# Splitting a run of four score products: a value product placed between the second and the third pair of heads, in a cross-attention and feed-forward kernel

## The chip, the cores and the metric

The kernel runs on all 8 cores of one Trainium2 chip. Every core computes four of the 32 batch elements by itself; nothing is exchanged between cores. The metric is device time in microseconds of the slowest core, from one launch. Before the change it is 232.58 us (median of three runs, 232.54 to 232.88).

## What is computed

The reference, cut to what matters, for 32 elements with 112 query rows, 375 context rows, width 256, 16 heads of 64 and a hidden width of 1024:

```python
lat = layernorm(_layernorm(x), ln_l_w, ln_l_b)
ctx = layernorm(context, ln_c_w, ln_c_b)
q = heads(lat @ Wq)
k, v = heads(split(ctx @ Wkv))
attn = softmax(clip(einsum('bhnd,bhsd->bhns', q, k) * D ** -0.5, -11, 11))
x = x + heads_joined(einsum('bhns,bhsd->bhnd', attn, v)) @ Wo + bo
n = _layernorm(x)
h = silu(n @ w1.T * s1) * (n @ w2.T * s2)
h = gelu(h @ h1.T * t1)
h = gelu(h @ h2.T * t2)
out = x + h @ w3.T * s3
```

## The kernel before

Each core holds its four elements (e = 0 to 3) in SBUF. The 16 heads of an element are taken as 8 pairs, so a core has 32 pairs, numbered g. Attention runs in 8 steps (`GROUPS`, t = 0 to 7) of four pairs each, two steps for one element. A projection is done in three passes with operands split into a high and a low part (`in_three`), to keep float32 accuracy with the faster matmul format.

TensorE works through one fixed order of units, written in `group(t)`. In a step t from 1 to 6 it is: the softmax sums of the step before (`sum_rows`, line 691), its products with the values (`pv`, line 704), the scores of four pairs (`qk`, line 679), three value products for 128 context rows by 512 columns each (`project_v`, six matmuls each, line 595), four key products (`project_k`, line 595), and in some steps an output projection or transposes. Step 0 has no value products of its own (they stand ahead of it) and step 7 has a small extra product before them.

A score product `qk(g)` is 12 matmul calls (24 records in the trace) on quarters of the array, 64 rows by 64 columns; its results fill two PSUM banks. The scores have three such slots of two banks in turn (`SLOTS = 3`), so `qk(g)` must wait until the exponential of pair g-3 has read its slot.

All other units of a step share a ring of two PSUM banks, taken in turn in the order of the list `users_of_group` (S sums, P products, V values, K keys):

```python
RINGS, SLOTS = 2, 3
RING = [u for u in USERS if u[0] in "KVQSP" and u not in PROLOGUE]
```

A step has nine of these units. From it follow the waits of `open_unit` in steps 1 to 6: the first value product waits until VectorE has taken the reciprocal of the sums (S); the second, until VectorE has normalised the products (P, `norm_o`); the third, until ScalarE has copied the first value product out of its bank; the first key product, until ScalarE has copied the second value product.

ScalarE and VectorE each have one queue in a written order. ScalarE's for one step, cut to what bears on the change:

```python
for g in PAIRS_OF[t]:
    exp(g)
if t:
    head_of_o(t - 1)
for unit in values_of(t):
    empty_v(*unit)
for unit in keys_of(t):
    empty_k(*unit)
```

`exp` (line 993) waits for the scores of its pair, `head_of_o` (line 960) rounds the normalised products of the step before, `empty_v` (line 950) copies a value product out of PSUM and `empty_k` (line 946) a key product. VectorE's order in a step is: reciprocal (line 1198) and normalisation (line 1207) of the step before, in odd steps the split of the next context (lines 1137, 1139), the clip of the four pairs (line 1180), their partial sums (lines 1190, 1193), and smaller work.

Of the kernel before, what the change touches and what calls it, by code (L numbers as in the profile page):

```python
# [65 lines left out]
GROUPS = E * PAIRS // GROUP  # L66
LAST_PAIRS = 2
PAIRS_OF = [list(range(GROUP * t, GROUP * (t + 1))) for t in range(GROUPS)]
# [21 lines left out]
def keys_of(t):  # L90

    e, half = divmod(t + 1, 2)
    return [(e, GROUP * half + n) for n in range(FIRST_KEYS - GROUP if t == 0 else 0, GROUP)] if t + 1 < GROUPS else []


def queries_of(t):
    return list(range(GROUP, PAIRS)) if t == 0 else []


def values_of(t):  # L100

    e, half = divmod(t, 2)
    return [(e,) + hc for hc in (V_HIGH if half else V_LOW)] if t else []


def output_of(t):

    return [t // 2 - 1] if t and t % 2 == 0 else []


def turns(t):

    return [t // 2 + 1] if t % 2 == 0 and t // 2 + 1 < E else []


def rows_of(t):

    return [ROWS_AT[t]] if t in ROWS_AT else []
# [46 lines left out]
def slot_bank(g, n):  # L165

    return RINGS + 2 * (g % SLOTS) + n
# [114 lines left out]
def program(nc, io, out):  # L282
    ff_copy = nc.dram_tensor("ff_copy", [P, FF_COLS], F32, kind="Internal").ap()
    with ExitStack() as ctx:
# [161 lines left out]
        def wait_emptied(eng, unit, engine):  # L446
            eng.wait_ge(emptied[engine], count(engine, unit))
# [12 lines left out]
        with nc.Block() as block:  # L460
# [114 lines left out]
            def _(pe):  # L575
# [5 lines left out]
                def open_banks(user):  # L581

                    for b in banks_of(user):
                        before = user_before(user, b)
                        if before is not None:
                            wait_emptied(pe, before, frees(before))

                def open_unit(unit):
                    open_banks(unit)
                    return bank(unit)  # L590

                def in_three(out, terms, start=True, stop=True):
                    passes = [(a, b) for sh, sl, mh, ml in terms for a, b in ((sh, mh), (sh, ml), (sl, mh))]
                    for n, (a, b) in enumerate(passes):
                        last = nc.tensor.matmul(out, a, b, start=start and n == 0, stop=stop and n == len(passes) - 1)  # L595
                    return last
# [20 lines left out]
                def project_k(e, pairs):  # L617

                    spaces = [open_unit(("K", e, m)) for m in pairs]
                    for k in range(KC):  # L620
                        if 0 in pairs:

                            wait_emptied(pe, ("X", e, k), "D")
                        for m, ps in zip(pairs, spaces):
                            w = slice(m * P, (m + 1) * P)
                            last = in_three(ps[:, 0:SKE], [(wkv_hi[:, k, w], wkv_lo[:, k, w],
                                                            ctxT_hi[e % 2][:, k, 0:SKE], ctxT_lo[e % 2][:, k, 0:SKE])],
                                            start=k == 0, stop=k == KC - 1)
                            if k == KC - 1:
                                last.then_inc(unit_ready, 1)  # L630
# [18 lines left out]
                def project_v(e, half, c):  # L649
                    w = slice(INNER + half * 512, INNER + (half + 1) * 512)  # L650
                    ps = open_unit(("V", e, half, c))
                    s = slice(c * SP_, (c + 1) * SP_)
                    in_three(ps[0:SP_, :], [(ctxT_hi[e % 2][:, k, s], ctxT_lo[e % 2][:, k, s], wkv_hi[:, k, w], wkv_lo[:, k, w])
                                            for k in range(KC)]).then_inc(unit_ready, 1)

                def project_q(*ms):
                    spaces = [open_unit(("Q", m)) for m in ms]
                    for k in range(KC):
                        if 0 in ms:

                            pe.wait_ge(x_split, k + 1)
                        for m, ps in zip(ms, spaces):
                            w = slice(m * P, (m + 1) * P)
                            last = in_three(ps[:, 0:ROWS], [(wq_hi[:, k, w], wq_lo[:, k, w], xT_hi[:, k, :], xT_lo[:, k, :])],
                                            start=k == 0, stop=k == KC - 1)
                            if k == KC - 1:
                                last.then_inc(unit_ready, 1)

                def qk(g):
                    e, m = divmod(g, PAIRS)  # L670
                    wait_emptied(pe, ("K", e, m), "A")
                    if e == 0:
                        wait_emptied(pe, ("Q", m), "A")
                    open_banks(("QK", g))
                    for c in range(SC):
                        for first in (0, HALF):
                            for h in range(2):
                                rows = slice(h * D, (h + 1) * D)
                                last = nc.tensor.matmul(banks[first:first + HALF, slot_bank(g, h), c * NQ:(c + 1) * NQ],  # L679
                                                        keys[rows, m, c * SP_ + first:c * SP_ + first + HALF],  # L680
                                                        q_full[rows, m, e * NQ:(e + 1) * NQ], start=True, stop=True)
                                if c == SC - 1:
                                    last.then_inc(scores_ready, 1)

                def sum_rows(t):

                    ps = open_unit(("S", t))
                    for n, g in enumerate(SUMMED_OF[t]):
                        pe.wait_ge(chunks_summed, g + 1)
                        for h in range(2):  # L690
                            last = nc.tensor.matmul(ps[h * D:(h + 1) * D, n * NQ:(n + 1) * NQ], ones[0:SP_, :],  # L691
                                                    sums[:, g % SUMS, h, :], start=True, stop=True)
                    last.then_inc(unit_ready, 1)

                def pv(t):
                    e, half = divmod(t, 2)
                    ps = open_unit(("P", t))
                    for hc in V_HIGH if half else V_LOW:
                        wait_emptied(pe, ("V", e) + hc, "A")
                    for n, g in enumerate(SUMMED_OF[t]):  # L700
                        pe.wait_ge(clipped, g + 1)
                        for c in range(SC):
                            for h in range(2):
                                last = nc.tensor.matmul(ps[h * D:(h + 1) * D, n * NQ:(n + 1) * NQ], v[0:KEYS_IN[c], c, 2 * (g % PAIRS) + h, :],  # L704
                                                        probs[0:KEYS_IN[c], g % PROBS, h, c, :], start=c == 0, stop=c == SC - 1)
                    last.then_inc(unit_ready, 1)
# [43 lines left out]
                def sum_low_bits(i):  # L750

                    ps = open_unit(("Z", 0)) if i == 0 else open_ff(("Z", i))
                    pe.wait_ge(low_ready, i + 1)
                    nc.tensor.matmul(ps[0:1, 0:1], low_seen[:, i:i + 1], ones[:, 0:1], start=True, stop=True).then_inc(unit_ready, 1)
# [15 lines left out]
                def group(t):  # L770
                    if t:
                        sum_rows(t - 1)
                        pv(t - 1)
                    for g in PAIRS_OF[t]:
                        qk(g)
                    if t == 1:
                        pe.wait_ge(tails["VH"], 1)
                    if t == GROUPS - 1:
                        sum_low_bits(0)
                    for unit in values_of(t):  # L780
                        project_v(*unit)
                    for unit in keys_of(t):
                        if t == 0:
                            pe.wait_ge(tails["K%d" % (unit[1] // 2)], 1)
                        project_k(unit[0], (unit[1],))
                    for m in queries_of(t):
                        pe.wait_ge(wq_cuts[m // 2], 1)
                        project_q(m)
                    for e in output_of(t):
                        project_o(e)  # L790
                    for e in turns(t):
                        transpose_ctx(e)
                    for e in rows_of(t):
                        transpose_rows(e)
# [675 lines left out]
```

## Time and profile before

| | |
|---|---|
| Time, median of 3 runs | 232.58 us (232.54 to 232.88) |
| The profiled execution's own time | 232.39 us |
| Its span on the slowest core (core 0) | 230.3 us; the others 227.8 to 230.1 us |
| TensorE matmuls busy | 222.9 us (97%) |
| TensorE weight loads busy | 205.4 us (89%) |
| VectorE busy | 158.4 us (69%) |
| ScalarE busy | 110.2 us (48%) |
| GpSimd busy | 10.9 us (5%) |
| Mean granted TensorE clock, core 0 | 0.997 of full speed |

The span is the time from the first to the last instruction of a core; the run's own time is 2.1 us more. PE is TensorE's matmul part, PEld its weight loads, DVE VectorE, ACT ScalarE and POOL GpSimd. A busy time of PE counts overlapping matmuls once, and the end of a matmul is modelled, its start is recorded.

### The profile page before, as it was taken

How to read it: one execution, taken by the hardware profiler on the slowest of the kernel's cores; microseconds unless marked ns; L12 is line 12 of the kernel's file. 1: busy time of each engine (PE TensorE's matmuls, PEld its weight loads, DVE VectorE, ACT ScalarE, POOL GpSimd, SP SyncE). 2: the span in 40 equal slices, each digit the busy share in tenths (PEclk: the TensorE clock that was granted, in tenths of full speed). 3: DMA queues.
4: the chain of work that ended last, by engine and by line, in shares of the span. 5: the costliest groups of instructions: out<-in, count | busy, mean ns of one | idle time of the engine just before them, and what ended most of it. 6: DMA issues, size and time to landing. Idle time of an engine off the chain costs nothing.

```text
span 230.3 us, 5482 instructions; the slowest of 8 cores (227.8 to 230.3 us)
## 1 busy us (share of the span) xinstructions
PE 222.9 (97%) x2270; PEld 205.4 (89%) x2270; DVE 158.4 (69%) x359; ACT 110.2 (48%) x197; POOL 10.9 (5%) x46
## 2 busy tenths in 40 slices
PE   7999999999999999999999999999999999999990
PEld 7888899899899898998998997999999989999990
DVE  3999688998907998539978089957999731333242
ACT  2568686643524626487496686129551121212200
POOL 1000600005000050000000000000000000000000
PEclk9999999999999999999999999999999999999998
DMA  6999876766746787766767100999000000000002
GB/s 129 248 352 284 255 158 160 143 144 142 139 108 210 231 230 242 202 212 141 167 141 165 66 3 4 269 276 336 37 0 0 0 3 0 0 0 0 3 21 64
DMA packets 13098, 30.42 MB, mean 132 GB/s; under 512 B 1424, under 2 KB 2960, under 8 KB 12816
## 3 DMA queue, kind: packets, MB, share of 16 engines
q1 hardware_dynamic: 12672, 29.68, 47.9%
q8 instruction: 20, 0.33, 0.6%
q10 hardware_dynamic: 400, 0.36, 0.5%
q14 instruction: 6, 0.05, 0.1%
HBM read 29.58 MB, written 11.99 MB: 181 GB/s over the span
## 4 chain that ended last, share of the span: by engine, by line
PE 91%; DVE 6%; issue 1%; ACT 0%; POOL 0%; POOLq 0%; DVEq 0%; ACTq 0%
PE banks L595 35%; PE banks L802 28%; PE banks L679 9%; PE banks L704 8%; PE banks L868 3%; PE banks L691 3%; PE banks L579 3%; PE banks L603 1%; DVE wkv_lo L1301 1%; DVE x_n L1173 1%; DVE x_stats L1161 1%; PE banks L723 1%; PE banks L714 1%; PE banks L746 0%; DVE ctxT_lo L1155 0%
## 5 line engine op out<-in xcount | busy, mean ns | idle before, releaser
L1098 ACT ACTIVATE full<-banks,smalls 128x448 f32<-128x448 f32 x16 | 9.9, 635 | 39.3 <-PE banks L802 39.3
L993 ACT ACTIVATE probs<-banks 128x672 f32<-128x672 f32 x32 | 20.9, 736 | 14.2 <-PE banks L679 14.1
L1198 DVE RECIPROCAL rden<-banks 128x448 f32<-128x448 f32 (+1 forms) x8 | 22.3, 2782 | 3.2 <-PE banks L691 3.2
L802 PE MATMUL banks<-b_lo,h 128*128 128x448 f32 x64 | 23.4, 365 | 0.0
L802 PE MATMUL banks<-b_hi,h 128*128 128x448 f32 x64 | 23.4, 365 | 0.0
L802 PE MATMUL banks<-a_hi,ff_early 128*128 128x448 f32 x64 | 23.3, 364 | 0.0
L802 PE MATMUL banks<-a_lo,ff_early 128*128 128x448 f32 x64 | 23.2, 362 | 0.0
L946 ACT COPY keys<-banks 128x375 f32<-128x375 f32 x32 | 15.0, 472 | 15.5 <-PE banks L595 15.5
L679 PE MATMUL banks<-q_full,keys 64*64 64x112 f32 x768 | 21.3, 260 | 0.0
L950 ACT COPY v<-banks 128x512 f32<-128x512 f32 x24 | 14.1, 588 | 13.7 <-PE banks L595 13.7
L679 PEld LDWEIGHTS banks<-q_full,keys 64*64 64x64 f32 x768 | 18.9, 133 | 2.0 <-issue 0.6
L595 PE MATMUL banks<-ctxT_hi,wkv_hi 128*128 128x376 f32 x60 | 20.4, 340 | 0.1
L595 PE MATMUL banks<-ctxT_hi,wkv_lo 128*128 128x376 f32 x60 | 20.1, 335 | 0.0
L595 PE MATMUL banks<-ctxT_lo,wkv_hi 128*128 128x376 f32 x60 | 20.1, 335 | 0.0
L595 PE MATMUL banks<-wkv_hi,ctxT_hi 128*128 128x512 f32 x48 | 19.5, 407 | 0.0
L595 PE MATMUL banks<-wkv_lo,ctxT_hi 128*128 128x512 f32 x48 | 18.7, 390 | 0.0
L704 PE MATMUL banks<-probs,v 128*64 128x112 f32 x360 | 18.7, 259 | 0.0
L595 PE MATMUL banks<-wkv_hi,ctxT_lo 128*128 128x512 f32 x48 | 18.7, 390 | 0.0
L1180 DVE TENSOR_SCALAR probs<-probs 128x672 f32<-128x672 f32 x32 | 15.5, 508 | 4.2 <-ACT probs L993 2.8
L704 PEld LDWEIGHTS banks<-probs,v 128*64 128x64 f32 x360 | 17.7, 136 | 0.0
L1409 DVE CAST a_hi<-full 128x448 fp32r<-128x448 f32 x8 | 3.1, 394 | 17.6 <-ACT full L1098 17.6
L1245 DVE TENSOR_TENSOR x<-banks,x 112x256 f32<-112x256 f32 x4 | 1.7, 424 | 18.4 <-PE banks L595 18.4
(166 smaller groups left out, 491.9 us busy)
## 6 DMA issues: line engine op xcount, KB each, us to landing
ff_copy<-in_ff_dram SPq DMA_DIRECT2D x44, 256.0 KB, 5.3
ff_early<-ff_copy SPq DMA_DIRECT2D x12, 512.0 KB, 4.7
h<-ff_copy SPq DMA_DIRECT2D x8, 512.0 KB, 9.5
ctx_in<-in_ctx_dram SPq DMA_DIRECT2D x3, 384.0 KB, 14.0
raw_q<-in_wq_dram SPq DMA_DIRECT2D x4, 256.0 KB, 9.6
raw_o<-in_wo_dram SPq DMA_DIRECT2D x1, 1024.0 KB, 13.6
w<-ff_copy SPq DMA_DIRECT2D x1, 1024.0 KB, 15.7
raw_kv_K<-in_wkv_K_dram SPq DMA_DIRECT2D x3, 256.0 KB, 9.5
```

What stands on the lines that cost most here:

```text
L579: nc.tensor.matmul(banks[:, 7, 0:P], ident[:], ident[:], start=True, stop=True)
L595: last = nc.tensor.matmul(out, a, b, start=start and n == 0, stop=stop and n == len(passes) - 1)
L679: last = nc.tensor.matmul(banks[first:first + HALF, slot_bank(g, h), c * NQ:(c + 1) * NQ], keys[rows, m, c * SP_ + first:c * SP_ + first + ...
L691: last = nc.tensor.matmul(ps[h * D:(h + 1) * D, n * NQ:(n + 1) * NQ], ones[0:SP_, :], sums[:, g % SUMS, h, :], start=True, stop=True)
L704: last = nc.tensor.matmul(ps[h * D:(h + 1) * D, n * NQ:(n + 1) * NQ], v[0:KEYS_IN[c], c, 2 * (g % PAIRS) + h, :], probs[0:KEYS_IN[c], g % ...
L802: made = nc.tensor.matmul(ps[:, cols], w_of(w[:, k, m * P:(m + 1) * P]), x_of(part[i][:, k, cols]), start=first and i == 0, stop=last and ...
L946: nc.scalar.copy(keys[:, m, 0:SK], bank(("K", e, m))[:, 0:SK]).then_inc(act_emptied, 1)
L950: nc.scalar.copy(v[:, c, 8 * half:8 * half + 8, :], bank(("V", e, half, c))[0:SP_, :].rearrange("p (h d) -> p h d", d=D)).then_inc(act_emp ...
L993: nc.scalar.activation(probs[:, g % PROBS].rearrange("p h c n -> p h (c n)"), banks[0:SP_, first:first + 2, 0:SC * NQ], ACT.Exp).then_inc( ...
L1098: nc.scalar.activation(full[:, m % 2, :], bank((name, m))[:, 0:ROWS], ACT.Gelu, scale=s[:, m:m + 1]).then_inc(act_emptied, 1)
L1180: nc.vector.tensor_scalar(p, p, float(np.exp(-CLIP)), float(np.exp(CLIP)), ALU.max, ALU.min).then_inc(clipped, 1)
L1198: nc.vector.reciprocal(rden[:, cols], bank(("S", t))[:, cols]).then_inc(rden_ready, 1)
```

## The change

In steps that have value products and are not the last one (t = 1 to 6), the first value product is issued after the scores of the second pair and before those of the third. The other two stay behind the scores. The wait of step 1 for the high half of the value weights (`tails["VH"]`) moves ahead of the scores. The lists that number the units and give them banks are not touched, nor are the orders of ScalarE and VectorE.

```diff
-                    for g in PAIRS_OF[t]:
-                        qk(g)
+                    values = values_of(t)
                     if t == 1:
                         pe.wait_ge(tails["VH"], 1)
+                    for n, g in enumerate(PAIRS_OF[t]):
+                        qk(g)
+                        if n == 1 and values and t < GROUPS - 1:
+                            project_v(*values.pop(0))
                     if t == GROUPS - 1:
                         sum_low_bits(0)
-                    for unit in values_of(t):
+                    for unit in values:
                         project_v(*unit)
```

## Rows read from the trace of the kernel before

**Rows 1.** The page: busy time of each engine over the span.

```profile
PE 222.9 (97%) x2270; PEld 205.4 (89%) x2270; DVE 158.4 (69%) x359; ACT 110.2 (48%) x197; POOL 10.9 (5%) x46
```

**Rows 2.** TensorE's waits over the whole span: us in total, times, longest.

```profile
PE banks L579 <- POOL ident L553: 1.5, 1, 1.5
PE banks L639 <- DVE ctxT_hi L1149: 0.2, 1, 0.2
```

**Rows 3.** The chain that ended last, in order of time: start, us, what; one piece of the start, steps 1, 2, 4, 6.

```profile
18.80 0.61 DVE wkv_lo L1301
...
40.24 2.67 PE banks L679 x96
...
52.31 2.32 PE banks L704 x48
54.63 2.56 PE banks L679 x96
...
84.33 2.32 PE banks L704 x48
...
118.84 2.56 PE banks L679 x96
```

**Rows 4.** TensorE in order of time, step 2: start us, us, engine, line.

```profile
54.56 1.09 PE L679 MATMUL banks<-q_full,keys 64*64 64x112 f32 x36
...
57.12 0.50 PE L595 MATMUL banks<-wkv_hi,ctxT_hi 128*128 128x512 f32 x1
...
58.61 0.39 PE L595 MATMUL banks<-wkv_hi,ctxT_hi 128*128 128x512 f32 x1
...
59.97 0.39 PE L595 MATMUL banks<-wkv_hi,ctxT_hi 128*128 128x512 f32 x1
```

**Rows 5.** ScalarE in order of time, steps 1, 2 and 6.

```profile
41.12 2.64 ACT L993 ACTIVATE probs<-banks 128x672 f32<-128x672 f32 x4 [2.54 <-PE banks L679]
...
55.51 2.60 ACT L993 ACTIVATE probs<-banks 128x672 f32<-128x672 f32 x4 [3.60 <-PE banks L679]
57.97 0.59 ACT L960 CAST oT_hi<-oT 128x448 fp32r<-128x448 f32 x1
58.81 0.59 ACT L950 COPY v<-banks 128x512 f32<-128x512 f32 x1 [0.26 <-PE banks L595]
...
119.72 2.60 ACT L993 ACTIVATE probs<-banks 128x672 f32<-128x672 f32 x4
```

**Rows 6.** Step 2's probabilities: duration ns min/median/max, first and last start.

```profile
L993 ACT ACTIVATE probs<-banks x4: 726/734/752, 55.5 to 57.4; 128x672 f32<-128x672 f32 x4
```

**Rows 7.** TensorE at the end of the query products, before step 0's scores.

```profile
26.04 0.36 PE L595 MATMUL banks<-xT_lo,wq_hi 128*128 128x448 f32 x1
26.24 0.37 PE L595 MATMUL banks<-xT_hi,wq_lo 128*128 128x448 f32 x1
26.54 0.33 PE L679 MATMUL banks<-q_full,keys 64*64 64x112 f32 x4
```

**Rows 8.** TensorE after its wait for a weight split, from 19.46 us.

```profile
19.46 0.44 PE L595 MATMUL banks<-ctxT_hi,wkv_hi 128*128 128x376 f32 x1
19.73 0.33 PE L595 MATMUL banks<-ctxT_lo,wkv_hi 128*128 128x376 f32 x1
19.90 0.33 PE L595 MATMUL banks<-ctxT_hi,wkv_lo 128*128 128x376 f32 x1
```

**Rows 9.** VectorE in order of time: end of step 0, steps 1, 2 and 4.

```profile
36.27 1.22 DVE L1301 TENSOR_TENSOR wkv_lo<-raw_kv_VH,wkv_hi 128x1024 fp32r<-128x1024 f32 x1
...
43.31 1.76 DVE L1180 TENSOR_SCALAR probs<-probs 128x672 f32<-128x672 f32 x4
...
52.36 2.96 DVE L1198 RECIPROCAL rden<-banks 128x448 f32<-128x448 f32 x1 [0.23 <-PE banks L691]
55.41 0.62 DVE L1207 TENSOR_TENSOR oT<-banks,rden 128x448 f32<-128x448 f32 x1
...
84.38 2.96 DVE L1198 RECIPROCAL rden<-banks 128x448 f32<-128x448 f32 x1
```

## The prediction

> **What bounds the kernel.** I read the busy times of the page first: TensorE's matmuls cover 97% of the span, VectorE 69%, ScalarE 48% [rows 1]. Then TensorE's waits: over the whole span it waits for another engine only twice, 1.7 us together, both in the first microseconds [rows 2]. Then the chain of waits: through steps 0 to 7 it consists of TensorE pieces that touch each other. In step 2 the value products of the last step end at 54.63 us, and the scores of four pairs take 2.56 us from there [rows 3]. So in the steps that the change touches TensorE never pauses. An engine that is always busy can't be given back a wait; any pause or extra matmul time in a step moves the end by as much. The question is therefore only whether the new order gives TensorE a pause that it didn't have.
>
> All that follows is worked out on step 2, in starts of matmuls, and then multiplied. The six runs of four scores are alike (2.67 us in step 1, 2.56 in step 6), and the exponentials begin 0.88 us behind the start of the scores in step 1 (41.12 against 40.24), step 2 (55.51 against 54.63) and step 6 (119.72 against 118.84) [rows 3, 5]. The steps between have the same distance.
>
> **What stays.** No matmul, copy or transfer is added or removed. Six value products change place, one in each of steps 1 to 6. SP's and GpSimd's queues are not passed. The wait for the high half of the value weights moves ahead of step 1's scores: its split ends at 36.27 + 1.22 = 37.49 us and those scores start at 40.24 [rows 3, 9]. It costs nothing, with 2.7 us to spare.
>
> **The first wait of the moved product.** It needs the bank of the sums, thus the reciprocal: 52.36 + 2.96 = 55.32 us in step 2 [rows 9]. The scores start at 54.56 and two pairs take half of 2.56, so the product is due at 55.84 instead of 57.12 [rows 3, 4]. It was 1.80 us late enough and is now 0.52: no pause, but little cover. In step 4 it is the same: the reciprocal starts at 84.38, just behind the sums' end at 84.33 [rows 3, 9]. I take 0.
>
> **Two more changes of the matmul's shape.** Scores use quarters of the array, 64 by 64; value products use it whole. Before, each step has one passage from scores to a value product. Its price shows in step 2: the first value product takes 58.61 - 57.12 = 1.49 us, the second 59.97 - 58.61 = 1.36, so 0.13 us for the passage [rows 4]. After, there are two such passages, 0.13 us more. The way back, from a full array product to scores, is new in a step. The nearest row is the end of the query products: matmuls start every 0.20 us (26.04, 26.24), and the first score matmul follows at 26.54 instead of 26.44, 0.10 us late [rows 7]. Together 0.23 us a step.
>
> The Trainium skill says, in TensorEngine Tiling (Array Packing), section Key Properties, that a change of tiling mode drains TensorE; this is a rule against the change, and the 0.13 and 0.10 us of these rows agree with it. A reader who took the tiling as free would have 0.23 us a step less in the sum; by the rule it stays in.
>
> **The wait of the third value product.** This is the large term. The third product uses the bank of the first, so it waits until ScalarE has copied the first. ScalarE copies it in its written order: behind the exponentials of all four pairs and behind the rounding of the step before. Before the change that was cheap, since the scores were all done when the first value product began. ScalarE rounds from 57.97, copies from 58.81 to 59.40 us, and TensorE starts the third product at 59.97 [rows 4, 5]. Spare: 0.57 us. After the change the third product follows the last scores by one value product, not by two, while ScalarE still can't copy before the last exponential. Step by step for step 2:
>
> - scores of two pairs: 54.56 to 55.84. First value product, 1.49 us, to 57.33. Passage 0.10: the other two pairs run from 57.43 to 58.71. Second value product, 1.49 us: the third is due at 60.20.
> - ScalarE: before, scores ended at 57.12 and the rounding began at 57.97, 0.85 us later [rows 4, 5]. After, it begins at 58.71 + 0.85 = 59.56, nothing else being in its queue. An instruction queued directly behind another starts some 0.11 us before the end of the former: four exponentials of 0.73 us take 2.60 us together, so one begins every 0.62 [rows 5, 6]. The copy thus begins at 59.56 + 0.59 - 0.11 = 60.04 and ends at 60.63.
> - A wait on another engine ends about 0.05 us behind that engine (split ended 18.80 + 0.61 = 19.41, matmul started 19.46) [rows 3, 8]. TensorE goes on at 60.68, a pause of 0.48 us.
> - After a pause the first weight load isn't hidden: in the same place the first two matmuls are 0.27 us apart and the next two 0.17 [rows 8]. That is 0.10 us more.
>
> So 0.48 + 0.10 = 0.58 us. Queued behind the waiting matmul on TensorE are the third value product, four key products and all later steps; ScalarE's copies and the next scores wait for these. Nothing takes the pause up again. The second value product needs the normalisation of the step before, done at 55.41 + 0.62 = 56.03 [rows 9], long before 58.71. The first key product needs the copy of the second value product, which follows the first copy by 0.6 us, at 61.2, and is due only at 60.68 + 0.10 + 1.36 = 62.1.
>
> **VectorE.** The last exponential of a step starts 1.59 us later on the clock (58.71 against 57.12), and so does the clip that follows. In odd steps VectorE is late with its clips anyway: 43.31 to 45.07 us in step 1 [rows 9]. There the last exponential would start at about 44.6, end at 45.35, the clip at 45.9: VectorE runs 0.8 us later and TensorE by the same 0.8, so the next reciprocal keeps its distance to the sums.
>
> **The sum.** A step grows by 0.13 + 0.10 + 0.48 + 0.10 = 0.81 us; the ways of rounding give 0.8 to 0.85. Six steps: 4.9 us. The profiled execution's own time is 232.39 us, so 237.3; the median before is 0.19 above it, so 237.5 us on the scale of the runs. Step 7 and all behind it only shift.
>
> **The bounds.** Least: passages and restart cost nothing and only the pause stays, 6 x 0.48 = 2.9 us, 235.4. Most: copies and rounding don't overlap (0.22 a step more) and the reciprocal's small cover is missed by 0.1 in each: 0.81 + 0.32 = 1.13 a step, 6.8 us, 239.3. I take the middle values because each is a row of the same kind of instruction on the same engine.
>
> **The rivals.**
>
> - *The drain alone.* If ScalarE empties the first product early enough, only 0.23 us a step stays: 6 x 0.23 = 1.4 us, 234.0. It needs the copy 0.5 us earlier, and the written order of ScalarE's queue speaks against it: that copy is behind the fourth exponential. Chance 6%.
> - *The reciprocal as the new wait.* The moved product pauses if the reciprocal starts more than 0.47 us behind the sums' end. VectorE would have to be later than TensorE, in the steps behind an odd one, where its queue has no gap (84.38 directly behind the work before). If its delay of 0.8 us there isn't matched by TensorE, three steps lose up to 0.4 us more: 1.2, 238.7. Chance 7%.
> - *The other side: the scores are held back by the exponentials.* An exponential begins every 0.62 us and a pair's scores take 0.64. The fourth pair needs the slot of the first: free at 55.51 + 0.73 + 0.05 = 56.29, due at 54.56 + 3 x 0.64 = 56.48. If the matmuls themselves were quicker and this wait paced them, the split into two runs would let ScalarE catch up behind the value product. The price is bounded by the spread of the six runs, 2.67 to 2.56, 0.11 us a step: 0.7 us, 231.9. It decides only if the copy of the first product is not late, that is with no pause; TensorE shows no wait in these steps [rows 2], against it. Chance 3%.
> - *It does nothing.* A gain of this kind that pays the drain exactly, or a pause that falls where TensorE waits anyway; there is no such place between step 1 and step 7. Chance 3%.
>
> The forecast has 81%. Range: the pause alone (235.4) to nearly the upper bound, 239.0; outside are the drain alone, the two cases near no change and the ends. What a measurement of this kernel can tell from no change is about 0.2%, 0.5 us. Slower holds the forecast and the first two rivals, 94%; same 3%; faster 3%.
>
> **What the changed profile would show.** TensorE's waits list a new group: line 595 waiting for ScalarE's copy (line 950), six times, near 0.5 us each. In the chain, ScalarE's lines 993, 960 and 950 stand in each of steps 1 to 6 between TensorE's. ScalarE's copy of the first value product has no idle time ahead of it, while VectorE's reciprocal still begins just behind the sums. Scores come in two pieces of 48, 1.28 us each, 0.10 us behind the value product. Step 7 is unchanged. The prediction is wrong if TensorE shows no wait at the third value product, or if a wait for line 1198 stands at the first.

## The result, and the profile after

The change makes the kernel slower: 237.76 us against 232.56 (medians of four runs each, measured in turn), ratio 1.022, 95% interval 1.0206 to 1.0233. That is 5.2 us; 4.9 were forecast, and 237.76 lies inside the forecast's range of 235.4 to 239.0. The median before moved from 232.58 to 232.56 us with the added runs. Single executions, of the kernel before too, take longer with a lower granted clock on one die (261.25 us at 0.82), and the times and ratios below leave them out.

The page of the changed kernel, answering to [rows 1]:

```profile
span 235.4 us, 5481 instructions; the slowest of 8 cores (233.3 to 235.4 us)
PE 226.1 (96%) x2270; PEld 204.3 (87%) x2270; DVE 158.8 (67%) x359; ACT 109.5 (47%) x197; POOL 10.9 (5%) x46
```

The busy time hides most of the loss: matmuls cover 3.2 us more and still 96% of the span. The weight loads show it better, with 1.1 us less in a span 5.1 us longer. TensorE's waits over the whole span of the changed kernel answer to [rows 2]:

```profile
PE banks L595 <- ACT v L953: 1.9, 6, 0.3
PE banks L579 <- POOL ident L553: 1.5, 1, 1.5
PE banks L603 <- DVE ctx_n L1134: 1.3, 1, 1.3
PE banks L639 <- DVE ctxT_hi L1152: 0.2, 1, 0.2
```

The first row is new: six waits for ScalarE's copy of a value product, one in each changed step. (Line 953 is line 950 of before, 963 is 960, 996 is 993, 1201 is 1198: the change adds three lines. Kernels with ScalarE's order changed too have three more on VectorE: the reciprocal is line 1204 there.) Each has 0.3 us, less than the pause really is, since the matmul before it is drawn with a modelled end 0.17 us past the time at which its successor would have started. The third row belongs to the start of core 4 and not to the change.

The chain that ended last, in order of time, step 2 of the changed kernel; it answers to the second block of [rows 3]:

```profile
52.52 0.92 PE banks L691 x16
53.44 2.31 PE banks L704 x48
55.76 1.31 PE banks L679 x48
57.07 1.59 PE banks L595 x6
58.66 0.86 PE banks L679 x24
59.52 0.02 issue
59.54 0.04 ACT probs L996
59.58 0.58 issue
60.17 0.73 ACT probs L996
60.89 0.45 ACT oT_hi L963
61.34 0.49 ACT v L953
61.84 0.04 issue
61.88 8.66 PE banks L595 x54
```

Read from top to bottom, the chain now leaves TensorE in the middle of the step: from the scores it goes through ScalarE's fourth exponential, its rounding and its copy of the first value product, and comes back at 61.88 us, when the third product may start. TensorE itself in the same stretch, in order of time, answering to [rows 4]:

```profile
55.69 0.71 PE L679 MATMUL banks<-q_full,keys 64*64 64x112 f32 x20
...
57.00 0.50 PE L595 MATMUL banks<-wkv_hi,ctxT_hi 128*128 128x512 f32 x1
...
58.26 0.40 PE L595 MATMUL banks<-wkv_hi,ctxT_lo 128*128 128x512 f32 x1
58.59 0.61 PE L679 MATMUL banks<-q_full,keys 64*64 64x112 f32 x16
...
59.90 0.50 PE L595 MATMUL banks<-wkv_hi,ctxT_hi 128*128 128x512 f32 x1
...
61.16 0.40 PE L595 MATMUL banks<-wkv_hi,ctxT_lo 128*128 128x512 f32 x1
61.88 0.50 PE L595 MATMUL banks<-wkv_hi,ctxT_hi 128*128 128x512 f32 x1 [0.32 <-ACT v L953]
62.22 0.39 PE L595 MATMUL banks<-wkv_lo,ctxT_hi 128*128 128x512 f32 x1
```

And ScalarE, answering to [rows 5]:

```profile
56.63 1.35 ACT L996 ACTIVATE probs<-banks 128x672 f32<-128x672 f32 x2 [3.60 <-PE banks L679]
59.54 1.35 ACT L996 ACTIVATE probs<-banks 128x672 f32<-128x672 f32 x2 [1.55 <-PE banks L679]
60.78 0.57 ACT L963 CAST oT_hi<-oT 128x448 fp32r<-128x448 f32 x1
61.23 1.08 ACT L953 COPY v<-banks 128x512 f32<-128x512 f32 x2
```

ScalarE is idle 1.55 us in the middle of its exponentials, from 57.98 to 59.54 us. The first value product is finished by 58.66 (58.26 + 0.40, by its modelled end), so for the last 0.9 us of this it lies in its bank and could be copied. ScalarE copies it only at 61.23, directly behind the rounding. The copies of the first and the second product are drawn as one group, as both were waiting.

The length of a step, from one start of the sums (line 691) to the next in the chain of a core, is a good measure here: it is free of the start of the kernel, which differs from core to core by the transfers. It repeats within 0.05 us from core to core, and differences of the kernels can be read from it to about that. A few single steps of single cores stand out: in the kernel before, step 5 of core 6 takes 14.97 us. In us, on core 0:

| Kernel | step 1 | 2 | 3 | 4 | 5 | 6 | sum |
|---|---|---|---|---|---|---|---|
| before | 14.39 | 17.75 | 14.26 | 17.75 | 14.45 | 17.31 | 95.91 |
| changed | 15.17 | 18.67 | 15.17 | 18.67 | 15.36 | 18.20 | 101.24 |
| growth | 0.78 | 0.92 | 0.91 | 0.92 | 0.91 | 0.89 | 5.33 |

### The profile page after: what moved, and what is told of

Its sections match the earlier page's. It is cut to its first block, busy times and chain, and to the rows that moved or that the text cites. A ratio compares the mean times of both kernels' runs of the same rounds, so it can differ in the third digit from the quotient of the medians.

```text
span 235.4 us, 5481 instructions; the slowest of 8 cores (233.3 to 235.4 us)
## 1 busy us (share of the span) xinstructions
PE 226.1 (96%) x2270; PEld 204.3 (87%) x2270; DVE 158.8 (67%) x359; ACT 109.5 (47%) x197; POOL 10.9 (5%) x46
## 4 chain that ended last, share of the span: by engine, by line
PE 82%; DVE 6%; ACT 5%; DMA 3%; issue 2%; SPq 0%; DVEq 0%
PE banks L595 32%; PE banks L805 27%; PE banks L679 8%; PE banks L704 7%; PE banks L871 3%; PE banks L691 3%; DMA raw_first<-in_first_dram 3%; ACT probs L996 2%; ACT v L953 1%; ACT oT_hi L963 1%; DVE wkv_lo L1304 1%; PE banks L603 1%; DVE x_n L1176 1%; DVE x_stats L1164 1%; PE banks L723 0%
## 5 line engine op out<-in xcount | busy, mean ns | idle before, releaser
L996 ACT ACTIVATE probs<-banks 128x672 f32<-128x672 f32 x32 | 21.5, 731 | 23.5 <-PE banks L679 23.3
L1183 DVE TENSOR_SCALAR probs<-probs 128x672 f32<-128x672 f32 x32 | 16.0, 509 | 11.2 <-ACT probs L996 9.7
L595 PE MATMUL banks<-wkv_hi,ctxT_hi 128*128 128x512 f32 x48 | 20.9, 436 | 1.9 <-ACT v L953 1.9
L679 PE MATMUL banks<-q_full,keys 64*64 64x112 f32 x768 | 21.9, 260 | 0.0
L953 ACT COPY v<-banks 128x512 f32<-128x512 f32 x24 | 13.6, 597 | 10.4 <-PE banks L595 10.4
L595 PEld LDWEIGHTS banks<-wkv_hi,ctxT_hi 128*128 128x128 f32 x48 | 9.0, 187 | 7.5 <-ACT v L953 4.5
```

The source lines that it names most:

```text
L953: nc.scalar.copy(v[:, c, 8 * half:8 * half + 8, :], bank(("V", e, half, c))[0:SP_, :].rearrange("p (h d) -> p h d", d=D)).then_inc(act_emp ...
L996: nc.scalar.activation(probs[:, g % PROBS].rearrange("p h c n -> p h (c n)"), banks[0:SP_, first:first + 2, 0:SC * NQ], ACT.Exp).then_inc( ...
L1183: nc.vector.tensor_scalar(p, p, float(np.exp(-CLIP)), float(np.exp(CLIP)), ALU.max, ALU.min).then_inc(clipped, 1)
```

## The experiments

Theory A is the prediction's: a pause at the third value product, made by the place of ScalarE's copy in its queue, plus a fixed price for each passage between matmul shapes. The rivals are that splitting the scores costs the time in itself, that another wait takes the pause's place, and that the moved wait for the weights has a part.

**The copy between the exponentials.** This takes the pause away and leaves TensorE's new order as it is.

```diff
-                    for g in PAIRS_OF[t]:
+                    copied = values_of(t)
+                    for n, g in enumerate(PAIRS_OF[t]):
                         exp(g)
+                        if n == 1 and copied and t < GROUPS - 1:
+                            empty_v(*copied.pop(0))
                     if t:
                         head_of_o(t - 1)
-                    for unit in values_of(t):
+                    for unit in copied:
                         empty_v(*unit)
```

> The changed kernel, with ScalarE copying the first value product out of PSUM between its second and third exponential instead of behind the rounding. Theory A (the cost is a pause of 0.49 us and a restart of 0.11 us at the third value product, made by the place of that copy in ScalarE's queue, plus about 0.3 us a step for the passages between matmul shapes): the pause goes, the passages stay, 232.6 + 6 x 0.3 = 234.4 us (234.0 to 234.8), and TensorE's waits for line 950's copy are gone. Rival B (splitting the run of scores costs the 5 us by itself, and the wait only shows where it is paid): no change against the changed kernel, 237.8. Rival C (the pause goes but TensorE waits for something else instead, the reciprocal or the next slot): between 235 and 237.5, with a new group among TensorE's waits.

Measured: 234.46 us, ratio to before 1.0081 (1.0053 to 1.0108). TensorE's waits for the copy are gone, and in steps 1 to 6 no wait for another engine took their place. Step 2 in the chain of this kernel:

```profile
53.71 2.32 PE banks L704 x48
56.02 1.31 PE banks L679 x48
57.33 1.59 PE banks L595 x6
58.92 1.31 PE banks L679 x48
60.24 9.95 PE banks L595 x60
```

TensorE's pieces touch each other again. The six steps together take 97.70 us on core 0 and within 0.03 us of that on six others, 1.8 more than before and 3.5 less than the changed kernel. (Core 1 alone takes 98.24: its step 1 is 0.55 us longer, as TensorE stops behind its first three score matmuls; the profile names no releaser for this.) So 3.5 of the 5.3 us were the pause and its restart, 0.59 us a step, and 1.8 us, 0.3 a step, are the price of splitting. Rivals B and C fall.

**The copy ahead of the rounding.** It differs in one place: ScalarE copies the first value product behind the fourth exponential.

```diff
                     for g in PAIRS_OF[t]:
                         exp(g)
+                    copied = values_of(t)
+                    if copied and t < GROUPS - 1:
+                        empty_v(*copied.pop(0))
                     if t:
                         head_of_o(t - 1)
-                    for unit in values_of(t):
+                    for unit in copied:
                         empty_v(*unit)
```

> The changed kernel, with ScalarE copying the first value product behind the fourth exponential but ahead of the rounding of the step before. Theory A, by the changed kernel's own step 2: the copy begins when the fourth exponential lets it, 0.45 us earlier than now, so TensorE goes on at 61.88 - 0.45 = 61.43 where it is due at 61.39: the pause is all but gone and the restart may still be paid in part, 234.5 to 235.2 us. If the exponentials alone were the cause and not the sum of the queue: less than 1 us gained, 237 us. Rival B: 237.8.

Measured: 235.22 us, ratio 1.0107 (1.0081 to 1.0132); the steps sum to 98.54 us on core 0, 0.14 a step more than with the copy between the exponentials. TensorE at the second and third value product of step 2, in order of time:

```profile
59.57 0.50 PE L595 MATMUL banks<-wkv_hi,ctxT_hi 128*128 128x512 f32 x1
...
60.83 0.40 PE L595 MATMUL banks<-wkv_hi,ctxT_lo 128*128 128x512 f32 x1
61.09 0.50 PE L595 MATMUL banks<-wkv_hi,ctxT_hi 128*128 128x512 f32 x1
61.43 0.39 PE L595 MATMUL banks<-wkv_lo,ctxT_hi 128*128 128x512 f32 x1
```

The third product was due 0.23 us behind 60.83, at 61.06, and started at 61.09, as ScalarE's copy ended at 61.04 (it began at 60.45 and took 0.59). That is a pause of 0.03 us, which the list of waits doesn't show at all. The restart is still paid in full: its first two matmuls are 0.34 us apart instead of 0.23. 0.03 + 0.11 = 0.14, the difference found in the steps. So a wait that is missed by a hair costs 0.11 us more here, and the expectation of a restart paid only in part didn't hold: the time lies 0.02 above its 234.5 to 235.2.

**More passages.** On top of the copy between the exponentials, in steps 2, 4 and 6 the second value product moves between the third and the fourth pair too.

```diff
-                        if n == 1 and values and t < GROUPS - 1:
+                        if n in ((1,) if t % 2 else (1, 2)) and values and t < GROUPS - 1:
                             project_v(*values.pop(0))
```

(and the same condition for ScalarE's copies)

> As the copy between the exponentials, and in steps 2, 4 and 6 the second value product moves too, between the scores of the third and the fourth pair, with its copy behind the third exponential. Three steps get one more passage each way. Theory A (each pair of passages costs 0.3 us of TensorE's time): 0.9 us more than with one split, 235.3 us. Rival (the passages are hidden, and the pause was the whole cost): as with one split, within 0.3 us of it.

Measured: 235.21 us, ratio 1.0105 (1.0076 to 1.0135). Steps 2, 4 and 6 take 18.46, 18.49 and 17.99 us where they took 18.06, 18.11 and 17.60; the odd steps are unchanged. So the second split costs 0.38 to 0.40 us, 0.1 more than the 0.3 of the first, and there is no wait in it. In the chain the scores of one pair alone take 0.74 us:

```profile
56.62 1.59 PE banks L595 x6
58.21 0.74 PE banks L679 x24
58.95 1.60 PE banks L595 x6
60.55 0.74 PE banks L679 x24
61.29 8.59 PE banks L595 x54
```

One pair's share of an unbroken run of four is 2.56 / 4 = 0.64 [rows 3], two pairs alone take 1.31, not 1.28. So besides the passages each run of scores has a fixed price of its own: one pair takes 0.74 us and the second adds 0.57, which leaves about 0.16. With the passages, 0.10 + 0.13 + 0.16 = 0.39, what the second split costs. Why the first is cheaper is told behind the experiments. The rival, hidden passages, falls.

**One pair further forward.** The value product stands behind the scores of the first pair, with ScalarE's copy behind its first exponential (`n == 0` in both places).

> The value product moves one pair further forward, behind the scores of the first pair, and ScalarE copies it behind its first exponential. By the reciprocal's times in the kernel before (free for TensorE at 55.37 us in step 2, product due at 54.56 + 0.64 = 55.20) it now comes before the reciprocal is done: a pause of 0.15 to 0.2 us in each of six steps, TensorE's waits name line 1198's reciprocal, and the time is 234.4 + 1.0 = 235.4 us. If the cover of the reciprocal were larger than worked out: 234.4, no such wait. If the drain of the passage and the pause lie beside each other: between the two, near 234.9.

Measured: 235.54 us, ratio 1.0133 (1.0112 to 1.0154). The time came out, the reasons only in part: TensorE waits for the reciprocal in two steps, not six.

```profile
PE banks L595 <- DVE rden L1204: 1.0, 2, 0.6
```

In steps 1, 3, 5 and 6 the growth over the copy between the exponentials is only 0.04 to 0.07 us. The wait itself is short there. In step 3 the scores start at 73.38 and the product at 74.20, 0.82 us later, as the reciprocal ends at 74.15; with no wait it would be the 0.74 that one pair takes in the run before, so it waits 0.08 us. The expected 0.15 to 0.2 took a pair's scores as 0.64. No restart comes on top: the first two matmuls of a value product behind scores lie 0.33 us apart in any case.

```profile
73.38 0.81 PE L679 MATMUL banks<-q_full,keys 64*64 64x112 f32 x24
74.20 0.50 PE L595 MATMUL banks<-wkv_hi,ctxT_hi 128*128 128x512 f32 x1
74.53 0.39 PE L595 MATMUL banks<-wkv_lo,ctxT_hi 128*128 128x512 f32 x1
```

In steps 2 and 4 the growth is 0.46 and 0.63 us. There VectorE is late, which its own timeline tells: in step 2 the reciprocal starts at 53.08 with nothing idle before it, in step 3 it had waited 1.16 us for the sums.

```profile
53.08 2.92 DVE L1204 RECIPROCAL rden<-banks 128x448 f32<-128x448 f32 x1
...
71.19 2.96 DVE L1204 RECIPROCAL rden<-banks 128x448 f32<-128x448 f32 x1 [1.16 <-PE banks L691]
```

**Two splits in every step.** It tests whether that lateness of VectorE grows into a bound: the condition of the run with more passages becomes `n in (1, 2)` in all of steps 1 to 6.

> As the run with more passages, but with both value products moved in all of steps 1 to 6, the copies behind the second and the third exponential. Theory A for the passages alone: three more steps at 0.33 us on top of 235.4, 236.4 us. Theory A with VectorE: with one split and no pause the reciprocal of steps 2 and 4 already starts 0.3 to 0.5 us behind the sums' end; one more product ahead of the fourth scores makes VectorE's last clip of the odd steps 1.6 us later and TensorE only 0.36, so the reciprocal is 1.2 us later still, past its cover of about 0.5, and TensorE waits for line 1198's reciprocal about 1.1 us in each of steps 2 and 4: 238.5 us (237.8 to 239.2). Rival (the reciprocal's lateness is absorbed): 236.4, no such wait.

Measured: 239.15 us (four runs within 0.2 us; before, on the same chip, spread widely, so the ratio 1.0227 has the interval 1.0148 to 1.0307). The time is at the upper edge of what was expected, since the two waits, 1.10 and 1.32 us, came out at the forecast's 1.1 and a little above. TensorE's waits have the new group, and TensorE's timeline shows both, in steps 2 and 4:

```profile
PE banks L595 <- DVE rden L1204: 2.4, 2, 1.3
```

```profile
58.27 0.50 PE L595 MATMUL banks<-wkv_hi,ctxT_hi 128*128 128x512 f32 x1 [1.10 <-DVE rden L1204]
...
92.97 0.50 PE L595 MATMUL banks<-wkv_hi,ctxT_hi 128*128 128x512 f32 x1 [1.32 <-DVE rden L1204]
```

The reciprocal's cover is real and finite: once the odd steps keep VectorE longer than they keep TensorE, it's gone.

**One step alone.** In the changed kernel the condition becomes `if n == 1 and t == 2`; ScalarE's order is that of before.

> The value product is moved in step 2 alone; ScalarE's order is that of the kernel before. Theory A: the costs of the steps add up, and step 2 grew by 0.93 us in the changed kernel, so 232.5 + 0.9 = 233.4 us, with one wait for line 950's copy. Rival: a single step's pause is taken up by the next step (TensorE catches up) and the time is within 0.3 us of before.

Measured: 233.65 us, ratio 1.0021 (0.9965 to 1.0078), too wide to decide. The steps of its trace decide: on core 0 they take 14.40, 18.69, 14.25, 17.75, 14.45 and 17.31 us, so step 2 grows by 0.94 and its neighbours by nothing. On cores 3, 4 and 5 step 5 is longer too (15.15, 14.87 and 16.98 us). That is not the move: ScalarE is late there behind a transfer (`ff_early`), as it is on core 6 of the kernel before.

> The same kernel as in the first run of the move in step 2 alone, whose runs spread too widely for a difference of 0.4%. Theory A: 232.5 + 0.94 (the growth of step 2 in its profile) = 233.4 us, a ratio near 1.004. Rival: within 0.1% of before.

Measured: ratio 1.0048 (1.0033 to 1.0063), 234.88 us against 233.86 of the kernel before on the same chip. The growth of a step stays to the end; no later step takes it up.

**The wait ahead.** The kernel before, with only `pe.wait_ge(tails["VH"], 1)` moved in front of step 1's scores.

> The kernel before, with nothing but the wait for the high half of the value weights moved ahead of step 1's scores. Theory A: the weights are split 2.7 us before those scores begin, so no change, within 0.2% of 232.5 us. Rival: the wait in front of the scores costs part of the 5 us.

Measured: ratio 1.0020 (0.9952 to 1.0089), not decided by time; step 1 takes 14.41 us (14.39 before), and the sum of the steps is 95.94 (95.91).

> The same kernel as in the first run with the wait moved alone. Theory A: a ratio of 1.000, within 0.2%. Rival: above 1.002.

Measured: ratio 1.0015 (1.0000 to 1.0029), 234.06 us against 233.86. Step 1 takes 14.40 us in its chain too. The interval touches both no change and 0.3%; where the moved wait acts, it costs nothing that the trace shows.

## Why the prediction held, and where it was off

| Term, us a step | forecast | step 2 of the changed kernel |
|---|---|---|
| A second run of scores | 0.00 | 0.16 |
| Wait of the fourth pair for its slot, gone | 0.00 | -0.10 |
| Second passage, scores to value product | 0.13 | 0.13 |
| Passage back, value product to scores | 0.10 | 58.59 - 58.26 - 0.23 = 0.10 |
| Pause at the third product | 0.48 | 61.88 - 61.16 - 0.23 = 0.49 |
| Restart | 0.10 | 0.34 - 0.23 = 0.11 |
| Sum | 0.81 | 0.89; the step grew by 0.92 |

The first two rows together are what the trace gives directly, 2 x 1.31 - 2.56 = 0.06 us. Runs of different length part them: in the chains of these kernels one pair takes 0.74 us, two 1.31, three 1.89 (91.08 in the run with one pair further forward).

```profile
91.08 1.89 PE banks L679 x72
```

Each further pair adds 0.57 to 0.58, so four would take 2.46. The run of four takes 2.56, and 2.67 in step 1. The missing 0.10 us (0.21 in step 1) is a wait of the kernel before, too short to stand in the list of waits: the fourth pair needs the slot of the first, and starts its weight loads 0.11 us behind the end of the first exponential (55.51 + 0.73 = 56.24 us in step 2):

```profile
55.51 0.73 ACT L993 ACTIVATE probs<-banks 128x672 f32<-128x672 f32 x1 [3.60 <-PE banks L679]
56.35 0.62 PEld L679 LDWEIGHTS banks<-q_full,keys 64*64 64x64 f32 x24
```

That this exponential sets the start, core 6 of the kernel before shows. In its step 5 ScalarE is late, and the first exponential ends at 106.09 + 0.71 = 106.80 us, 2.21 us behind the start of the scores, instead of 1.68 us behind it as in step 2. The fourth pair is late by as much: its matmuls start at 106.94, 0.14 us behind the exponential, as in step 2 (57.12 - 0.74 = 56.38 against 56.24). Now the wait is long enough to be named:

```profile
106.09 0.71 ACT L993 ACTIVATE probs<-banks 128x672 f32<-128x672 f32 x1
...
104.59 1.96 PE L679 MATMUL banks<-q_full,keys 64*64 64x112 f32 x72
106.94 0.81 PE L679 MATMUL banks<-q_full,keys 64*64 64x112 f32 x24 [0.40 <-ACT probs L993]
```

In the changed kernel a value product stands between, and the slot is free long before. So a split costs 0.10 + 0.13 + 0.16 = 0.39 us, and the first split gives 0.10 back, 0.21 in step 1. That makes 0.29 and 0.18 us. With the copy between the exponentials step 1 grew by 0.19 and the others by 0.29 to 0.36; up to 0.07 us of this is not accounted for.

- **The pause** is the main term and it was right in place, cause and size. ScalarE's rounding began 0.88 us behind the scores (60.78 against 59.90; forecast 0.85), and its copy followed. The first experiment shows that the queue's order makes the pause: with ScalarE's copy moved, 3.5 us come back, with TensorE's order untouched. The second shows its arithmetic: 0.45 us earlier leaves 0.03.
- **The passages** cost what the two rows of before said, 0.10 us on the way to the scores and 0.13 on the way back. The Trainium skill says (TensorEngine Tiling (Array Packing), Key Properties) that a change of tiling mode drains TensorE, and the trace agrees with a gap at each change. Of the 0.13, 0.11 lies between the first two matmuls of the value product (0.34 us instead of 0.23), as behind a pause.
- **Two terms were missing.** I gave two pairs half the time of four, and took TensorE as never pausing in these steps. The first left out the 0.16 us that a second run of scores costs, the second the 0.10 us for which the fourth pair was waiting. That they nearly cancel, so that the sum misses only 0.06 us, is luck. In step 1, where 0.21 came back, the step grew the least, 0.78. The net 0.06 us is most of the difference between 4.9 and 5.3 us in the steps.
- **VectorE** kept its distance as forecast, but only because the pause holds TensorE back by as much: in the changed kernel the reciprocals of steps 2 and 4 start 0.05 and 0.04 us behind the sums' end. The rival with the reciprocal wasn't what happened. It is what happens next, when the pause is taken away and more is put in front of the scores.
- **The rival on the faster side** had a mechanism that is there: in the kernel before the exponentials do hold the fourth pair back, and the split gives that time back, 0.10 us a step, as its price of up to 0.11 said. It was set aside with a due time of 56.48 us, worked out from the mean of 0.64 us a pair, which has the wait in it; with 0.575 a pair the fourth was due at 54.56 + 1.73 = 56.29, and it began at 56.38. Its outcome, a faster kernel, didn't come all the same: the split costs 0.39 us and the pause comes on top.
- **The drain alone** gave 234.0 us as a case of its own; the run that makes this case real gives 234.46, the missing 0.06 us a step included.

## What to carry to other kernels

Where one engine's pieces touch all along the chain of waits, moving its work gives nothing by itself; ask what the move does to the units that share its banks. The consumer's queue decides that: before a unit is moved ahead on one engine, find the place of its copy in the other engine's written order and move both. Even then a split of a run costs 0.39 us here, 0.10 and 0.13 for the two changes of matmul shape and 0.16 for the second run of scores, so work of one shape belongs together. And a mean over a run can have a wait in it that no list names: compare runs of different length before the mean is used as a cost.

## What was not expected of the hardware

- A pause of 0.03 us cost 0.14: the first two matmuls behind it lay 0.34 us apart instead of 0.23.
- The restart isn't paid where a value product waits directly behind scores: waits of 0.08 us made the step 0.04 to 0.07 us longer, and one of 0.46 us (step 2, one pair further forward) made it 0.46 longer. There the first two matmuls lie 0.33 us apart with and without a wait.
- One pair of scores alone takes 0.74 us in the chain, two take 1.31, three 1.89 and four 2.56, the last with a wait of 0.10 in it. Why that wait is 0.21 us in step 1 the traces don't show.
